# A two-layer perceiver on one core: rotation on turned operands, halves on two engines, roots on ACT, and queries without folding

## The chip, the cores and the metric

The kernel runs on one core of one Trainium2 chip. The metric is device time in microseconds (us) of one execution; lower is better. TensorE is PE (its weight loads are PEld), VectorE is DVE, ScalarE is ACT, GpSimd is POOL, and SyncE (SP) issues most transfers.

## The reference

64 latent rows of width 128 pass through six layers, each added to the latents after a plain layer norm; two of them attend to a context of 6272 rows.

```python
x = x + _L0_xattn_ref(ctx, ctx, _layernorm(x), ...)   # 1 head over 6272 context rows
x = x + _L0_attn_ref(_layernorm(x), ...)              # own layer norm, 8 heads over 64 rows, scrambled output
x = x + _L0_ffn_ref(_layernorm(x), ...)               # rotation, 16 causal heads, then top 2 of 8 experts
x = x + _L1_xattn_ref(_layernorm(x), ctx, ctx, ...)   # 16 heads of 64 over 6272 context rows
x = x + _L1_attn_ref(_layernorm(x), ...)              # linear attention, 16 heads
x = x + _L1_ffn_ref(_layernorm(x), ...)               # top 2 of 8 experts, GELU
...
out = att.reshape(S, B, D, H).sum(axis=-1).reshape(B, S, D)     # the scrambled output of layer 2
r1 = x1 * cos - x2 * sin                                        # the rotation of layer 3, even and odd columns
r2 = x1 * sin + x2 * cos
```

## The kernel before

There is no planner: each engine has a program of its own, written out by hand, that it runs strictly in order, and the engines meet on semaphores. `step(name)` adds one to an engine's running count, `after(name)` waits for that count, `sig(name)` is a semaphore for one purpose, and `own(ins)` makes DVE wait for its own instruction before it goes on.

The first layer (to about 35 us) loads the context, turns it into `ctxT_hi`/`ctxT_lo` (float16 pairs) and attends with one head. The **middle layers**, the second and third, work on 64 rows, so that nearly each step is one small instruction that waits for another engine. `moments` takes mean and variance on DVE; the inverse root is two POOL instructions (`inverse_root`, L843 and L844: add, then power -0.5); `normed` (L421) applies both. In the second layer the scores of 8 heads lie as 128 rows by 4 heads; after the softmax, `PT2` is their turned copy, `att2` the result on 64 partitions, `turned` (L545) spreads each head over 8 places with a mask, and 8 products with `pick` (L1246) sum them. In the third layer `rope_a`, `rope_b` and `qin` rotate `xf` on DVE, PE turns `xf` (L1257) and `qin` (L1261), products give keys and queries, DVE builds `Kb3`, PE the scores (L1270), DVE maximum and difference (L574, L575), ACT the exponentials (L983), PE turns them (L1276), DVE copies them (L577), and L580 starts on the sums. The experts follow: `top_two`, `wf3`, `exp3`, and products L1313.

For the fourth layer, weights are folded while the middle layers run: `fold4(h)` makes for each of 16 heads two products of 64 x 128 operands (Wq with Wk, Wv with Wp), ACT's `fold_copy` takes both out of PSUM (L956). Places where PE would stand still hold `busy(n, b)`: n products of 512 columns whose results nobody reads. PE runs both kinds in program order, like everything else.

The fourth layer starts with `queries`: one product per head of its folded weights with `xnT4`. `queries4` on ACT turns three groups of heads (`QUERIES`) into `qk_hi` and `qk32`, POOL makes `qk_lo`. For the first group of 128 queries a maximum over all keys is needed first: `first_strips` alternates two strips of 512 keys that ACT copies out (L1034) and DVE compares (`best`), and one that DVE reduces straight from PSUM. The maximum becomes `shiftcols`, PE turns it (`turned_shifts`), DVE scales it (`shift_rows`, L651). Then a loop over 52 positions (8 groups by 6 blocks of keys, and 4 rests) keeps PE in work: `scores4`, DVE adds the shift, ACT makes two exponentials (`ph4` in float16 and `P`), POOL their difference, `weighted_hi` and `weighted_lo` sum. The last two layers are again short steps.

## Time and profile before

| what | value |
|---|---|
| three runs | 276.22, 279.0, 288.43 us; median 279.0 |
| profiled execution, its own time | 273.91 us |
| its span, first to last instruction | 272.1 us |
| mean clock granted to PE | 0.981 |
| busy in the span | PE 258.0 us (95%), DVE 192.7 (71%), ACT 147.1 (54%), POOL 135.9 (50%) |
| chain that ended last | PE 79%, DVE 11%, ACT 3% |

Busy PE includes the filler products, so 95% doesn't say that PE does useful work for 95% of the span. About 1.8 us of the execution lie outside the span.

### The profile page before, as it was taken

To read this page: it belongs to the slowest core of one execution; us is meant where nothing else is said; L and a number is where in the kernel's file an instruction comes from. 1 tells how busy PE (TensorE), PEld (TensorE's weight loads), DVE (VectorE), ACT (ScalarE), POOL (GpSimd) and SP (SyncE) were. 2 spreads that over 40 slices of the span, in tenths; PEclk is the share of its full clock that TensorE was granted. 3 is DMA by queue.
4 is the path that set the end of the run, shared out by engine and by line. 5 is a ranking of instruction groups with operands and counts; after the bars stand their busy time and mean duration, and the time that the engine had idled before them with its cause. 6 is when DMAs were issued, how large, how long until landed. Compare 5 with 4: busy or idle time off the path is not lost.

```text
span 272.1 us, 7788 instructions
## 1 busy us (share of the span) xinstructions
PE 258.0 (95%) x3351; PEld 209.9 (77%) x3351; DVE 192.7 (71%) x425; ACT 147.1 (54%) x300; POOL 135.9 (50%) x97
## 2 busy tenths in 40 slices
PE   7989998999998699999999999999999999999995
PEld 6647856555466499999999998999999999994393
DVE  3897754234538998888988789978888965564444
ACT  2975423231135666664865866866666667771240
POOL 1665010203123566667665899875775866751102
PEclk9999999669999999999999999999999999999999
DMA  7980891000000000000000000000000000000000
GB/s 211 403 264 2 344 364 34 0 0 2 0 0 2 0 2 4 2 2 2 0 4 2 4 2 0 2 2 4 2 2 0 2 2 4 2 2 0 0 4 5
DMA packets 4093, 11.48 MB, mean 42 GB/s; under 512 B 902, under 2 KB 1430, under 8 KB 3803
## 3 DMA queue, kind: packets, MB, share of 16 engines
q1 hardware_dynamic: 3768, 10.71, 11.2%
q8 instruction: 26, 0.43, 0.7%
q10 hardware_dynamic: 290, 0.27, 0.3%
q14 instruction: 9, 0.07, 0.1%
HBM read 10.95 MB, written 0.03 MB: 40 GB/s over the span
## 4 chain that ended last, share of the span: by engine, by line
PE 79%; DVE 11%; ACT 3%; issue 2%; POOL 1%; DMA 1%; ACTq 0%; POOLq 0%; DVEq 0%
PE bank L1077 13%; PE bank L1424 8%; PE bank L1381 8%; PE bank L1409 8%; PE bank L1383 8%; PE bank L1382 8%; PE bank L1411 7%; PE bank L1339 7%; DVE ctxT_lo L455 3%; PE bank L1445 1%; DVE cm L476 1%; DMA x<-in_x 1%; ACT prob L1009 1%; DVE bank L671 1%; DVE cm L637 1%
## 5 line engine op out<-in xcount | busy, mean ns | idle before, releaser
L889 POOL TENSOR_TENSOR prob<-prob 128x1024 f16<-128x1024 f32 (+1 forms) x50 | 102.1, 2044 | 46.7 <-ACT prob L1010 46.6
L1009 ACT ACTIVATE prob<-bank 128x512 f16<-128x512 f32 (+1 forms) x100 | 59.2, 592 | 51.9 <-DVE bank L671 50.4
L671 DVE TENSOR_TENSOR bank<-bank,shift 128x512 f32<-128x512 f32 x96 | 66.3, 698 | 25.1 <-PE bank L1383 23.9
L1381 PE MATMUL bank<-qk_hi,ctxT_hi 128*128 128x128 f16 x388 | 69.9, 220 | 0.8 <-ACT acc L997 0.8
L1383 PE MATMUL bank<-qk_hi,ctxT_lo 128*128 128x128 f16 x388 | 69.9, 220 | 0.0
L1382 PE MATMUL bank<-qk_lo,ctxT_hi 128*128 128x128 f16 x388 | 69.9, 219 | 0.0
L637 DVE TENSOR_REDUCE cm<-bank 128x1 f32<-128x512 f32 (+1 forms) x96 | 58.7, 648 | 3.6 <-PE bank L1339 3.5
L1010 ACT ACTIVATE prob<-bank 128x512 f32<-128x512 f32 (+1 forms) x100 | 59.6, 596 | 0.0
L1409 PE MATMUL bank<-ctx_hi,prob 128*128 128x129 f16 x392 | 49.9, 220 | 2.0 <-ACT prob L1010 2.0
L1411 PE MATMUL bank<-ctx_lo,prob 128*128 128x128 f16 x392 | 49.8, 219 | 0.0
L1411 PEld LDWEIGHTS bank<-ctx_lo,prob 128*128 128x128 f16 x392 | 38.4, 98 | 4.5
L1382 PEld LDWEIGHTS bank<-qk_lo,ctxT_hi 128*128 128x128 f16 x388 | 37.9, 98 | 4.8
L1409 PEld LDWEIGHTS bank<-ctx_hi,prob 128*128 128x128 f16 x392 | 38.3, 98 | 2.6 <-issue 1.8
L1381 PEld LDWEIGHTS bank<-qk_hi,ctxT_hi 128*128 128x128 f16 x388 | 37.9, 98 | 1.6 <-ACT acc L997 1.0
L1383 PEld LDWEIGHTS bank<-qk_hi,ctxT_lo 128*128 128x128 f16 x388 | 37.9, 98 | 0.0
L1339 PE MATMUL bank<-ctxT_hi,qk_hi 128*128 128x512 f16 (+1 forms) x96 | 35.0, 366 | 0.7 <-DVE cm L637 0.6
L1424 PE MATMUL bank<-ctx_hi,prob 128*128 128x129 f16 x392 | 31.3, 220 | 0.0
L1077 PE MATMUL bank<-ctxT_hi,ident 128*128 128x512 f16 x93 | 26.6, 398 | 0.0
L843 POOL TENSOR_SCALAR tiny<-mv 64x1 f32<-64x1 f32 x7 | 1.7, 237 | 49.6 <-DVE mv L417 49.6
L1424 PEld LDWEIGHTS bank<-ctx_hi,prob 128*128 128x128 f16 x392 | 24.9, 98 | 0.5
L956 ACT ACTIVATE big<-bank 128x256 f32<-128x256 f32 x16 | 5.8, 381 | 21.3 <-PE bank L1077 21.1
L1077 PEld LDWEIGHTS bank<-ctxT_hi,ident 128*128 128x128 f16 x93 | 7.9, 101 | 10.8 <-issue 4.8
(356 smaller groups left out, 363.9 us busy)
## 6 DMA issues: line engine op xcount, KB each, us to landing
w<-in_ctx SPq DMA_DIRECT2D x4, 512.0 KB, 7.8
w<-in_w SPq DMA_DIRECT2D x2, 1024.0 KB
ctx<-in_ctx SPq DMA_DIRECT2D x2, 512.0 KB, 5.2
const<-in_const SPq DMA_DIRECT2D x1, 643.0 KB, 9.6
wv<-in_L_attn_Wv SPq DMA_DIRECT2D x1, 512.0 KB, 11.0
w<-in_w SPq DMA_DIRECT2D x2, 256.0 KB, 7.5
ew<-in_ew SPq DMA_DIRECT2D x1, 512.0 KB
w<-in_wq4t SPq DMA_DIRECT2D x1, 512.0 KB, 3.6
```

The costliest lines, as they stand in the source:

```text
L637: v.reduce_max(dst, bank[6 + n % 2][:, 0:width], AX).then_inc(sig("strip_max"), 1)
L671: v.tensor_tensor(o, o, over(shift4[:, g % 4, :], 4), ALU.add).then_inc(sig("shifted4"), 1)
L889: g.tensor_tensor(pl4[:, s, 0:width], P[:, s, 0:width], ph4[:, s, 0:width], ALU.subtract).then_inc(sig("prob4_lo"), 1)
L1009: a.activation(ph4[:, s, at], bank[2 * s + j][:, 0:width], ACT.Exp, scale=SOFT)
L1010: a.activation(P[:, s, at], bank[2 * s + j][:, 0:width], ACT.Exp, scale=SOFT).then_inc(sig("prob4"), 1)
L1077: return mm(o, lhsT, rhs, start=True, stop=True)
L1381: mm(o, ctxT_hi[:, tile, :], qk_hi[:, at], start=(i == 0), stop=False)
L1382: mm(o, ctxT_hi[:, tile, :], qk_lo[:, at], start=False, stop=False)
L1383: ins = mm(o, ctxT_lo[:, tile, :], qk_hi[:, at], start=False, stop=(i == len(tiles) - 1))
L1409: mm(o[:, 0:D + 1], ph4[:, s, a:a + 128], ctx_hi1[:, tile, 0:D + 1], start=(kind == "block" and b == 0 and (g % 2 == 0 or g == GROUPS - 1) ...
L1411: ins = mm(o[:, 0:D], ph4[:, s, a:a + 128], ctx_lo[:, tile, :], start=False, stop=False)
L1424: ins = mm(sums4(p, t)[:, 0:D + 1], pl4[:, s, a:a + 128], ctx_hi1[:, tile, 0:D + 1], start=False, stop=(kind == "rest" and (i == len(todo) ...
```

## The change

- **Roots**: the power on POOL goes. ACT takes a square root (`root(i)`), DVE a reciprocal of it. ACT's functions lie in tables, so `preload_act_table` switches between Sqrt and Exp at hand-placed points: 15 loads in all, against 3 before. The last exponential of the sixth layer moves from ACT to POOL as a power of e.
- **Second layer**: key bias and head mask in one instruction (`Kb2`); the turned exponentials are copied half by DVE and half by ACT; `att2` and `turned` lie on 128 partitions, so that the spread is 2 instructions of 256 columns and `pick` 4 products.
- **Third layer**: `xf` is written with even columns first; PE turns it twice in two orders, and DVE rotates the turned result with three instructions on 128 x 64 that give `qinT` itself. Weight rows are permuted on the host to match. Difference, exponentials and turned copies go in halves, one by DVE, one by ACT; `exp3` in halves too. The mask of a partition's own four experts replaces two instructions.
- **Fourth layer**: only heads 0 and 1 are folded for queries. `first_halves` makes the 14 others' plain queries, ACT spreads them into `heads4`, and `queries` multiplies pairs with `wk4t`; heads 2 to 9 in position 0, heads 10 to 15 in position 3 (`LATE_QUERIES`). The Wv-Wp folding stays, in another order. Strips to copy rotate over three banks. `weighted_hi` waits for the float16 exponentials alone (`prob4_hi`). A POOL memset of 2048 columns (`hz6`) moves into the loop.
- **Transfers**: `wq4t` shrinks to 64 KB and lies in `a0`; `wq4n` (512 KB) is loaded behind it on the same SP queue.

```diff
-            dve.wait_ge(sig("rstd1"), 1)
+            dve.wait_ge(sig("root1"), 1)
+            own(v.reciprocal(tiny[:, 7:8], roots[:, 1:2]))
...
+            v.scalar_tensor_tensor(Kb2[:], over(bank[2][:, 0:64], 4), col("L0_attn_bk"), each(k("head_k2"), 64),
+                                   ALU.add, ALU.mult).then_inc(step("kb2"), 1)
...
+            dve.wait_ge(*after("pt2a_ps"))
+            v.tensor_copy(PT2[:, 0, :], bank[0][:, 0:128]).then_inc(step("pt2"), 1)
...
-            for h in range(0, 8, 4):
-                v.tensor_tensor(turned[:, h:h + 4], heads2[:, h:h + 4, :].unsqueeze(2).broadcast_to([64, 4, 8, 16]),
-                                k("turn", 64).unsqueeze(1).unsqueeze(3).broadcast_to([64, 4, 8, 16]),
+            own(v.tensor_tensor(heads2, attv[:, :, 0:16], each(rd2[:], 16), ALU.mult))
+            for h in range(0, 4, 2):
+                v.tensor_tensor(turned[:, h:h + 2], heads2[:, h:h + 2, :].unsqueeze(2).broadcast_to([128, 2, 8, 16]),
+                                k("turn").unsqueeze(1).unsqueeze(3).broadcast_to([128, 2, 8, 16]),
                                 ALU.mult).then_inc(sig("turned"), 1)
...
-            dve.wait_ge(sig("rstd2"), 1)
-            normed(xf[:], x2[:], 2, tiny[:, 9:10], "xf")
...
+            dve.wait_ge(sig("root2"), 1)
+            own(v.reciprocal(tiny[:, 9:10], roots[:, 2:3]))
+            even_odd = x2[:].rearrange("p (i two) -> p two i", two=2)
+            v.tensor_scalar(xf[:, 0:128].rearrange("p (two i) -> p two i", two=2), even_odd, mv[:, 2, 0:1], tiny[:, 9:10],
+                            ALU.subtract, ALU.mult)
+            v.tensor_scalar(xf[:, 128:192], even_odd[:, 0, :], mv[:, 2, 0:1], tiny[:, 9:10],
+                            ALU.subtract, ALU.mult).then_inc(step("xf"), 1)
             dve.wait_ge(*after("qinT_ps"))
-            v.tensor_copy(qinT[:], bank[0][:, 0:64]).then_inc(step("qinT"), 1)
+            v.tensor_tensor(rope_a[:], bank[1][:, 0:64], k("cos"), ALU.mult)
+            own(v.tensor_tensor(rope_b[:], bank[0][:, 0:64], k("sin"), ALU.mult))
+            v.tensor_tensor(qinT[:], rope_a[:], rope_b[:], ALU.add).then_inc(step("qinT"), 1)
...
+            for half, name in enumerate(("s3a", "s3b")):
+                at = slice(4 * half, 4 * half + 4)
+                v.tensor_tensor(s3v[:, at], sview[:, at], each(mx3[:, at], 64), ALU.subtract).then_inc(step(name), 1)
+            dve.wait_ge(*after("pt3a_ps"))
+            v.tensor_copy(PT3[:, 0:2, :].rearrange("p c q -> p (c q)"), bank[0][:, 0:256]).then_inc(step("pt3"), 1)
...
-            inverse_root(tiny[:, 15:16], tiny[:, 14:15], mv[:, 5, 1:2], 1e-5, "rstd5")
+            g.memset(heads4, 0.0).then_inc(sig("heads4_zero"), 1)
+            pool.wait_ge(*after("x3"))
...
             for n in range(LAST - 1):
+                if n == LATE_QUERIES + 1:
+                    query_lo(2)
...
+                if n == SPLIT - 3:
+                    pool.wait_ge(sig("qk4_ps"), 3)
+                    g.memset(hz6[:], 0.0).then_inc(sig("hz6_zero"), 1)
...
+            pool.wait_ge(*after("d6"))
+            g.tensor_tensor(d6[:, 1:2], euler[:], d6[:, 0:1], ALU.pow).then_inc(sig("e6"), 1)
...
+            def root(i, scale=1.0, e=0):
+                act.wait_ge(*after(f"mv{i}"))
+                a.activation(roots[:, i:i + 1], mv[:, i, 1:2], ACT.Sqrt, bias=eps[0:64, e:e + 1], scale=scale).then_inc(
+                    sig(f"root{i}"), 1)
...
+            a.preload_act_table(ACT.Sqrt)
...
+            def fold_copy(*parts):
...
+                for i in parts:
+                    act.wait_ge(sig("fold4_ps"), i + 1)
+                    if i in (2, 3):
+                        a.activation(a4[:, i - 2, :], bank[4 + i][:, 0:128], ACT.Copy).then_inc(sig("fold4"), 1)
+                    else:
+                        first = 4 * (i // 4)
+                        a.activation(v4_pairs[:, first:first + 4, i % 2, :],
+                                     bank[6 + i % 2][:, :].rearrange("p (h d) -> p h d", h=4),
+                                     ACT.Copy).then_inc(sig("fold4"), 1)
+            root(1, 1.0 + 1e-5, 1)
+            a.preload_act_table(ACT.Exp)
...
-            fold_copy(3, 4, 5, 6, 7, 8, 9)
+            act.wait_ge(*after("pt2b_ps"))
+            a.activation(PT2[:, 1, :], bank[2][:, 0:128], ACT.Copy).then_inc(sig("pt2b"), 1)
+            a.preload_act_table(ACT.Sqrt)
+            fold_copy(0)
+            root(2)
...
+            a.preload_act_table(ACT.Exp)
+            fold_copy(2, 3)
...
+            a.preload_act_table(ACT.Sqrt)
+            for half, name in enumerate(("exp3a_ps", "exp3b_ps")):
+                act.wait_ge(*after(name))
...
+            root(5)
+            a.preload_act_table(ACT.Exp)
...
+            act.wait_ge(sig("heads4_ps"), 1)
+            act.wait_ge(sig("heads4_zero"), 1)
+            for half in range(2):
+                at = slice(64 * half, 64 * half + 64)
+                a.activation(heads4[at, :, at], bank[2][at, 0:448].rearrange("p (j t) -> p j t", j=7),
+                             ACT.Copy).then_inc(sig("heads4"), 1)
+            queries4(1)
...
+                if n == LATE_QUERIES:
+                    queries4(2)
...
+            a.preload_act_table(ACT.Sqrt)
             turned_copy(PAIRS - 1)
+            root(6)
+            a.preload_act_table(ACT.Exp)
...
+            a.preload_act_table(ACT.Sqrt)
+            act.wait_ge(*after("mv6e"))
+            a.activation(ve6[:, 0, :], mv6[:, :, 1], ACT.Sqrt, bias=eps[:, 2:3]).then_inc(sig("root6e"), 1)
...
+            def fold4(*places):
...
+                        head = slice(64 * (n - 8), 64 * (n - 8) + 64)
+                        one(bank[n - 2][:, 0:128], wq4t[head, :], wk4t[head, 0, :]).then_inc(sig("fold4_ps"), 1)
...
+                    first, odd, j = 4 * (n // 10), (n - n // 10 * 10) // 4, (n - n // 10 * 10) % 4
+                    if n in (10, 14):
+                        pe.wait_ge(sig("fold4"), 3 + odd)
+                    head = slice(64 * odd, 64 * odd + 64)
+                    ins = one(bank[6 + odd][:, 128 * j:128 * j + 128], wv4t[head, first + j, :], wp4t[head, first + j, :])
+                    if j == 3:
+                        ins.then_inc(sig("fold4_ps"), 1)
...
+            fold4(3)
+            busy(4, 5)
+            for h in range(4):
+                if h % 2 == 0:
+                    pe.wait_ge(sig("turned"), h // 2 + 1)
+                ins = mm(bank[2][0:64, 0:128], k("pick")[:, 64 * h:64 * h + 64],
+                         turned[:, h, :, :].rearrange("p b g -> p (b g)"), start=(h == 0), stop=(h == 3))
             ins.then_inc(step("o2_ps"), 1)
-            fold4(7, 8, 9)
+            fold4(4, 5)
...
+            nc.tensor.transpose(bank[1][:, 0:64], xf[:, 0:128], ident[0:64, 0:64])
+            nc.tensor.transpose(bank[0][:, 0:64], xf[:, 64:192], ident[0:64, 0:64]).then_inc(step("qinT_ps"), 1)
+            nc.tensor.transpose(bank[2][:, 0:64], xf[:, 0:128], ident[0:64, 0:64]).then_inc(step("xfT_ps"), 1)
+            busy(2, 3)
...
+            fold4(6, 7)
+            busy(5, 3)
+            for half in range(2):
...
+            busy(1, 3)
...
-            fold4(15)
...
+            fold4(8, 9)
             busy(4, 4)
...
-            busy(18, 3)
+            fold4(10, 11, 12, 13)
+            busy(3, 3)
+            fold4(14, 15, 16, 17)
+            busy(7, 3)
...
+                    o = bank[QUERY_BANKS[j]][:, at:at + (64 if h < 2 else 128)]
+                    if h < 2:
+                        ins = one(o, a4[:, h, :], xnT4[:])
+                    else:
+                        ins = one(o, wk4t[:, h // 2, :], heads4[:, h // 2 - 1, :])
+                ins.then_inc(sig("qk4_ps"), 1)
+            def first_halves(*js):
+                for j in js:
+                    ins = one(bank[2][:, 64 * j - 64:64 * j], wq4n[:, j, :], xnT4[:])
+                if js[-1] == 7:
+                    ins.then_inc(sig("heads4_ps"), 1)
...
-                        pe.wait_ge(sig("prob4"), units_before(n) + i // 4 + 1)
+                        pe.wait_ge(sig("prob4_hi"), units_before(n) + i // 4 + 1)
...
-            queries(1, 2, 3, 4, 5)
...
-            first_strips(0)
...
+            strip_scores(1, 0, 8)
+            copied_strip(0)
+            copied_strip(1)
+            strip_scores(2, 0, 9)
+            copied_strip(2)
+            first_halves(1, 2)
+            strip_scores(3, 0, 10)
+            copied_strip(3)
+            copied_strip(4)
+            strip_scores(4, 0, 11)
+            copied_strip(5)
+            copied_strip(6)
+            first_halves(3, 4)
+            copied_strip(7)
+            first_halves(5, 6, 7)
+            pe.wait_ge(sig("first_copied"), 8)
...
+                    pe.wait_ge(sig("heads4"), 2)
+                    queries(1, 2, 4, 6, 8)
+                    turned_shifts(0)
                     continue
...
+                if n == LATE_QUERIES:
+                    pe.wait_ge(sig("qk4_32"), 2)
+                    queries(2, 10, 12, 14)
+                if n == LATE_QUERIES + 4:
+                    pe.wait_ge(sig("qk4_lo"), 3)
...
 QUERIES = ((0, 128), (128, 640), (640, 1024))
```

## Rows read from the trace of the kernel before

**Rows 1.** The page, part 2: clock granted to PE, 40 equal slices, tenths.

```profile
PEclk9999999669999999999999999999999999999999
```

**Rows 2.** Stretches: length, PE, PEld, DVE, ACT, POOL busy (count), PEclk, DMA, GB/s.

```profile
38.00:49.00 11.00, 9.82 (x76) 7.34 (x77) 5.14 (x15) 4.51 (x13) 0.78 (x3) 1.00 0.34 95
...
49.10:59.30 10.20, 10.02 (x30) 4.64 (x28) 3.82 (x10) 1.52 (x5) 0.75 (x2) 0.50 0.00 0
...
170.00:240.00 70.00, 70.00 (x1127) 65.73 (x1125) 53.84 (x98) 47.94 (x97) 48.72 (x25) 1.00 0.01 2
```

**Rows 3.** Timeline (start us, us, engine, line): a root on POOL, and its reader.

```profile
47.54 0.21 POOL L843 TENSOR_SCALAR tiny<-mv 64x1 f32<-64x1 f32 x1 [10.85 <-DVE mv L417]
...
47.84 0.56 POOL L844 TENSOR_TENSOR tiny<-tiny,halfpow 64x1 f32<-64x1 f32 x1
...
48.51 0.34 DVE L421 TENSOR_SCALAR xf<-x,mv,tiny 64x128 f32<-64x128 f32 x1 [1.06 <-POOL tiny L844]
...
70.29 0.16 DVE L611 RECIPROCAL sum<-sum 128x1 f32<-128x1 f32 x1
```

**Rows 4.** Timeline of ACT in the last layer: a table load and what follows.

```profile
261.32 1.28 ACT L1069 ACT_TABLE_LOAD   x1
...
262.62 0.20 ACT L1069 ACTIVATE d<-d 128x1 f32<-128x1 f32 x1
```

**Rows 5.** Timeline of the second layer, DVE and PE.

```profile
36.80 0.34 DVE L421 TENSOR_SCALAR xn<-x,mv,tiny 64x128 f32<-64x128 f32 x1 [0.51 <-POOL tiny L861]
...
40.74 0.42 DVE L533 TENSOR_TENSOR ctx<-bank,mx 128x256 f32<-128x256 f32 x1
...
43.91 1.28 DVE L545 TENSOR_TENSOR acc<-att,const 64x512 f32<-64x512 f32 x2
...
44.65 1.96 PE L1246 MATMUL bank<-acc,const 64*64 64x128 f32 x16 [0.68 <-DVE acc L545]
...
46.65 0.28 DVE L549 TENSOR_TENSOR x<-x,bank 64x128 f32<-64x128 f32 x1 [1.45 <-PE bank L1246]
```

**Rows 6.** Timeline of the third layer, from rotation to softmax, DVE and PE.

```profile
53.53 0.22 DVE L565 COPY qinT<-bank 128x64 f32<-128x64 f32 x1 [3.22 <-PE bank L1261]
...
54.58 0.28 DVE L567 TENSOR_SCALAR KT<-bank,cols 128x64 f32<-128x64 f32 x1 [0.82 <-PE bank L1077]
...
56.04 1.91 PE L1270 MATMUL bank<-prob,Q 128*128 128x512 f32 x2
...
57.99 0.69 DVE L574 TENSOR_REDUCE mx<-bank 128x8 f32<-128x512 f32 x1 [2.21 <-PE bank L1270]
...
62.97 0.25 DVE L580 RECIPROCAL rd<-bank 64x16 f32<-64x16 f32 x1 [1.20 <-PE bank L1077]
...
69.58 1.02 PE L1307 MATMUL bank<-ew,y3T 128*128 128x512 f32 x2
```

**Rows 7.** Timeline of the third layer's end: PE, PEld and ACT.

```profile
64.69 0.52 PEld L1077 LDWEIGHTS bank<-w 64*128 64x128 f32 x4 [0.17 <-issue]
...
67.58 0.27 PE L1299 MATMUL bank<-const,y 64*128 64x64 f32 x1
...
70.63 0.60 ACT L988 ACTIVATE prob<-bank 128x512 f32<-128x512 f32 x1 [0.83 <-PE bank L1307]
...
72.83 4.06 PE L1077 MATMUL bank<-ctxT_hi,ident 128*128 128x512 f16 x18
...
76.85 0.27 PE L1319 MATMUL bank<-const,xn 64*128 64x64 f32 x1
```

**Rows 8.** Timeline of the fourth layer's start: ACT and DVE.

```profile
79.30 1.08 ACT L1034 ACTIVATE ctx<-bank 128x512 f16<-128x512 f32 x2 [0.72 <-PE bank L1363]
...
84.19 1.12 ACT L1034 ACTIVATE ctx<-bank 128x512 f16<-128x512 f32 x2
...
88.22 0.29 DVE L651 TENSOR_SCALAR shift<-bank 128x128 f32<-128x128 f32 x1 [0.40 <-PE bank L1347]
```

**Rows 9.** Timeline of PE at the fifth layer's start.

```profile
249.98 0.27 PE L1524 MATMUL bank<-const,xn 64*128 64x64 f32 x1 [0.23 <-DVE xn L421]
```

More of the change, by code:

```diff
@@ L175, in build @@
         w4 = sb("w4", [128, 4, 8, D])
-        wq4t, wk4t, wv4t, wp4t = (w4[:, i] for i in range(4))
+        wq4n, wk4t, wv4t, wp4t = (w4[:, i] for i in range(4))
         w5 = sb("w5", [128, 4, D])
@@ L436, in _ @@
             moments(x0[:], 0, "mv0")
-            dve.wait_ge(sig("rstd0"), 1)
+            dve.wait_ge(sig("root0"), 1)
+            own(v.reciprocal(tiny[:, 0:1], roots[:, 0:1]))
             normed(xn[:], x0[:], 0, tiny[:, 0:1], "xn1")
@@ L621, in _ @@
                                        ALU.subtract, ALU.mult))
-            dve.wait_ge(sig("rstd4"), 1)
+            dve.wait_ge(sig("root4"), 1)
+            own(v.reciprocal(tiny[:, 13:14], roots[:, 4:5]))
             dve.wait_ge(sig("x2b"), 1)
@@ L628, in _ @@
             moments(x3[:], 5, "mv5")
-            dve.wait_ge(sig("rstd5"), 1)
+            dve.wait_ge(sig("root5"), 1)
+            own(v.reciprocal(tiny[:, 15:16], roots[:, 5:6]))
             normed(xn[:], x3[:], 5, tiny[:, 15:16], "xn4")
@@ L788, in _ @@
             moments(x5[:], 7, "mv7")
-            dve.wait_ge(sig("rstd7"), 1)
+            dve.wait_ge(sig("root7"), 1)
+            own(v.reciprocal(tiny[:, 5:6], roots[:, 7:8]))
             normed(xt6[:], x5[:], 7, tiny[:, 5:6], "xt6")
@@ L817, in _ @@
             dve.wait_ge(*after("mv6e"))
-            v.tensor_scalar(ve6[:, 0, :], mv6[:, :, 1], 1e-6, None, ALU.add).then_inc(step("ve6"), 1)
             for e in range(4):
@@ L1008, in exponentials @@
                     at = slice(512 * j, 512 * j + width)
-                    a.activation(ph4[:, s, at], bank[2 * s + j][:, 0:width], ACT.Exp, scale=SOFT)
+                    a.activation(ph4[:, s, at], bank[2 * s + j][:, 0:width], ACT.Exp, scale=SOFT).then_inc(
+                        sig("prob4_hi"), 1)
                     a.activation(P[:, s, at], bank[2 * s + j][:, 0:width], ACT.Exp, scale=SOFT).then_inc(
@@ L1051, in _ @@
                     a.activation(w16_hi[:, e, :], w16[:, e, :], ACT.Copy).then_inc(sig("w16_hi"), 1)
+            a.preload_act_table(ACT.Sqrt)
             turned_copy(PAIRS - 1)
+            root(6)
+            a.preload_act_table(ACT.Exp)
             act.wait_ge(*after("kmin5"))
@@ L1057, in _ @@
             a.activation(tq5[:, 2, :], tq5[:, 0, :], ACT.Exp).then_inc(sig("qexp5"), 1)
+            a.preload_act_table(ACT.Sqrt)
+            root(7)
             a.preload_act_table(ACT.Gelu)
@@ L1067, in _ @@
                     sig("hz6"), 1)
-            act.wait_ge(*after("d6"))
-            a.activation(d6[:, 1:2], d6[:, 0:1], ACT.Exp).then_inc(sig("e6"), 1)
+            a.preload_act_table(ACT.Sqrt)
+            act.wait_ge(*after("mv6e"))
+            a.activation(ve6[:, 0, :], mv6[:, :, 1], ACT.Sqrt, bias=eps[:, 2:3]).then_inc(sig("root6e"), 1)
         @block.tensor
@@ L1216, in _ @@
             fold4(0)
+            busy(1, 5)
             pe.wait_ge(*after("xd2"))
```

366 lines of the change are left out of this document (161 added, 205 removed), and 12 rows, old and new, of the table STEPS.

## Prediction

> **What bounds the kernel now.** I read first the clock line of the page [rows 1]. It is at 9 throughout but for two slices, 8 and 9, about 54 to 68 us, so the middle layers hold a stretch in which PE was slowed. The windows give its edges [rows 2]: clock 1.00 in 38 to 49 us, which is 2.4 GHz, and 0.50 in 49.1 to 59.3, which is 1.2 GHz. The same view shows the fourth layer's loop, 170 to 240 us: PE 70.00 of 70, DVE 53.84, ACT 47.94, POOL 48.72. There PE alone sets the time, and faster work elsewhere buys nothing. The loop lies between the shift at 88.51 and the fifth layer's transpose at 249.98 [rows 8, 9]; the change can earn only before it and behind it, apart from the PE work that it takes out of the loop or puts in.
>
> Ahead of the loop busy shares mislead, since PE runs folding and fillers there. So I read the timeline, what each small step waited for. Two kinds of limit show. In the first an engine hands over to another: DVE waits 1.06 for POOL's root [rows 3], PE waits 0.68 for `turned` and DVE 1.45 for the picks [rows 5]. In the second PE's queue is last: the transposes of y3 at 67.58 and xn at 76.85 show no wait, they came straight behind fillers [rows 7], so whatever becomes ready sooner waits for PE's order. At the fourth layer's start it is ACT's copies: 0.72 wait for PE, then 1.08 for two [rows 8].
>
> **Roots.** On POOL a root is 0.21 + 0.56 with a gap, and 1.06 us of waiting for DVE [rows 3]. After, ACT takes a Sqrt; the trace has none, the nearest ACT instruction of such size takes 0.20 [rows 4]. Then a DVE reciprocal, 0.16 for 128x1 [rows 3], and hand-overs as in the rows, 0.04 to 0.1 each. About 0.5 replaces 1.06, so 0.55 where nothing else is late. Bounds for the Sqrt: 0.1 to 0.6 (an ACT instruction of 512 columns [rows 7]), which makes the gain 0.15 to 0.65; I take 0.20 because the tile has one column. The first root gains nothing, as that layer waits for the context. At root 1, DVE waited only 0.51, until then it was busy itself [rows 5]: 0.3.
>
> **Table loads** are the price: 15 against 3. The one switch of the trace takes 1.28, and the next Exp starts 0.02 later [rows 4]: 1.30. Most of the new ones stand where ACT waits (it is busy 4.51 of 11.00 and 1.52 of 10.20 us [rows 2]), so I cost them at nothing; the cover is ACT's wait for DVE's moments. Three lie close to the path: ahead of the `exp3` copies, ahead of `qk_hi`, ahead of the last GELU. In full each would be 1.30. The row supports a switch without a tail. The Trainium skill speaks against the change here: "ScalarE: Activation LUTs", section "What ACT_TABLE_LOAD costs", puts about 1.38 us of drain behind each load of 1.28, 2.66 a switch, and "Rules for kernel authors" asks to finish one set before the next. The trace agrees on the load and shows no drain; by the skill's price the three exposed places would give 271.2 in place of my forecast.
>
> **Second layer.** Two `turned` of 128x256 instead of 64x512: the nearest row is 0.42 for 128x256 [rows 5], against 0.64. The picks are 16 records of 0.1225 (1.96) and become 8, 0.98. Before, from 43.91 to the addition at 46.65 is 2.74 [rows 5]. After: 0.42, 0.1 hand-over, first pair 0.49, second pair 0.49, 0.04, about 1.55 with nothing in PE's way; PE holds a fold (0.26) and four fillers (0.222 each [rows 7]) ahead of it, 1.15 that begin before the spread and end with the first one, so I take 1.64: gain 1.1. Halving the copy of `PT2` over two engines gives 0.25 (a 128x256 DVE copy of 0.42 becomes 128x128 on each, 0.29 as in rows 8, less a hand-over; bounds 0 to 0.3). Bias and mask in one instruction drop about 0.28 and make one slower: 0.1 (bounds -0.1 to 0.3). With root 1, **1.75**.
>
> **Rotation.** Before, from 46.65 to the keys at 54.58 is 7.93 [rows 5, 6], the fold products, the two turns and the copy all behind one another, DVE waiting 3.22 for PE. After, from the same point DVE has 0.28 for the addition, some 0.5 of moments (the add at 46.65 to the root at 47.54 [rows 3, 5]), the root 0.5, two writings of `xf` (0.34 and less; strided, so up to 0.47 each): 1.9. PE has two folds 0.52, a bias, the causal mask and a filler, about 2.0 by the records of rows 6 and 7. The two are level. Then the turns 0.35, three DVE steps on 128x64 at 0.22 each [rows 6] 0.65, the key product and its hand-over 0.4: 3.4. Gain **4.5** at full clock. If PE still runs at 1.2 GHz, its terms double: gain 2.6.
>
> **Keys to softmax.** 54.58 to 57.99 is 3.41, 1.91 of which are the two products of scores at half clock; the same shape at full clock takes 1.02 [rows 6]. With 1.0 for `Kb3` and the first wait, that leaves 2.05: gain **1.35**, nothing if the clock stays down. From the maximum to L580 is 4.98 [rows 6]. Halves let the second half's turns be two instead of four (about 0.45 at the slow clock), the copy be shared (0.3), the value products begin early (0.2), the exponentials overlap (0.07): gain **1.0**, bounds 0.3 to 1.6.
>
> **Experts.** Folding is moved here: eight products of 0.26 and ten fillers of 0.222 replace 18 fillers (4.06 in all [rows 7]), 4.3 against 4.0, and xn's transpose came straight from them: -0.3. The y3 transpose also comes behind folds and fillers, so roots 3, 4 and 5 bring 0.06. `exp3` in halves, 0.39 for 0.60, earns 0.1 if its table load (1.30) is over by then. Sum **-0.15**.
>
> **Fourth layer's start.** 76.85 to 88.51 is 11.66 [rows 7, 8]. The copies on ACT last from 79.30 to 85.31, 6.0 for eight of about 0.54 that make 4.4; with three banks ACT should rarely wait, 4.25. The head-wise queries leave this stretch: seven plain products instead, that fill PE beside copies. A spread of 64x448 on ACT (nearest row 128x512, 0.54 to 0.60 [rows 7, 8]) comes behind the copies; its reader is the `heads4` wait on PE in position 0, behind which queue the queries, `turned_shifts` and all the loop, so that it costs 0 if PE has scores in front of it and 0.6 if not. I take 0.25 and **2.0**, bounds 0 to 3.
>
> **Loop and tail.** Queries of heads 10 to 15, three products of 0.27, enter a loop that PE fills: **-0.8**. The earlier `prob4_hi` wait gives nothing there. The memset on POOL delays `pl4`, but POOL is busy 48.72 of 70 [rows 2]: 0, at worst 1.8 once, as long as DVE's and ACT's work of that width. At the fifth layer PE waited 0.23 for xn [rows 9], which limits root 6; root 7 ends behind fillers. **0.3**. The DMA of 64 KB more ahead of `wk4t` costs nothing, as its first reader stands in the third layer and the queues are idle there (0.00 in 49.1 to 59.3 [rows 2]); up to 0.5 if it is late.
>
> **Sum.** 1.75 + 4.5 + 1.35 + 1.0 - 0.15 + 2.0 - 0.8 + 0.3 = 9.95. The profiled execution took 273.91, so 263.96. The three runs lie 2.3 (lowest) and 5.1 (median) above it; I add 3.7, between them: **267.7**.
>
> **Rivals.** (B) The clock falls all the same. Before it fell, PE was busy for 9.82 of 11.00 us [rows 2], much of it with folding of 64 rows and small picks, and the change leaves small products and waits in place. Against it: the stretch gets shorter and folds are put where it idles. Price: 1.9 of the rotation, 1.35 of the scores, 0.5 of the softmax, 3.75 in all: 271.5. (C) A switch of tables costs twice its row, which the single row cannot exclude when the next instruction is of another kind: 1.30 more at three places, less 0.4 of slack, 3.5: 271.2. (D) PE's queue stays last in the third layer: the folds moved there are as long as what they follow, as at 67.58 and 76.85, where no wait was left [rows 7]. Then only the second layer, the start, loop and tail count, 1.75 + 2.0 - 0.8 + 0.3 = 3.25: 274.4. (E) Slower: the table loads stand on the path. ACT runs in order, so a load ahead of a root also delays every copy behind it; all twelve further ones exposed are 15.6, and the time is 283.3. It overtakes the gain from the eighth exposed load on (9.95 / 1.30 = 7.7). Against it: ACT's idle time in the middle [rows 2].
>
> **How the numbers follow.** Forecast 0.58, B 0.18, C 0.06, D 0.11, E 0.07. Runs of this kernel tell about 2% from no change, 5.6 us: faster means under 273.4, slower over 284.6. Faster: nearly all of the forecast, most of B and C, a third of D, 0.77; slower: the upper half of E, 0.04; the rest, 0.19, is within. The range, 260.5 to 276: the lower end is the sum with the start at 3, the softmax at 1.6 and all roots in full, and the lower offset; the upper end takes in B, C and D. E and the tails left out are under 2 in 10.
>
> **What would show it.** The clock line without its two low slices; about 1.6 from `turned` to x2, 3.4 from there to the key product's reader; score products 1.02; DVE waiting about 0.3 for ACT's root; ACT's copies in 4.3 without waits; a load of 1.28 ended before each root is wanted; the loop of the same length but for 0.8. Wrong would be: roots that wait for a load, PE at half clock up to the experts, transposes behind folds that no longer wait for anything, PE waiting for `heads4`.

## The result, and the profile after

The changed kernel takes 266.63 us in the median of four runs (264.84 to 266.76); the kernel before 277.61 (274.65 to 288.43). The ratio is 0.9665, with a 95% interval of 0.9581 to 0.9749. In a later comparison it was 0.9809 (0.9659 to 0.9959), which is below 1 but doesn't exclude a gain of under 2%. The ratios leave out every run more than 1.5% above the fastest of its kernel in that comparison; of those counted of the kernel before, in the later one, one lasts 272.32 us with a mean granted clock of 0.994, one 274.49 with 0.981, one 276.19 with 0.974.

The profiled execution took 266.57 us, its span is 264.8. The page's clock line, which had two slices at 6 [rows 1], has none:

```profile
PEclk9999999999999999999999999999999999999999
```

The windows over the same stretches as before [rows 2] (length, busy us with count of PE, PEld, DVE, ACT, POOL, then the granted clock):

```profile
38.00:49.00 11.00, 10.73 (x62) 6.22 (x61) 5.27 (x19) 5.06 (x9) 0.00 (x0) 1.00 0.61 204
49.10:59.30 10.20, 9.97 (x59) 4.95 (x57) 4.82 (x15) 5.27 (x9) 0.89 (x2) 1.00 0.00 0
170.00:240.00 70.00, 69.37 (x1102) 64.80 (x1100) 51.37 (x94) 47.16 (x93) 44.95 (x22) 1.00 0.01 2
```

The middle stretch runs at 1.00, and ACT, which was busy 1.52 us in it, now is for 5.27: table loads, and exponentials and copies in halves. (The same microseconds hold more stages than before: they reach from xf to behind the softmax, before they ended at the maximum.) In the loop PE still has next to no pause.

The timeline of DVE, one row for each stage's end. They answer to [rows 3, 5, 6, 8]; behind each start stands the idle time and who ended it:

```profile
38.65 0.34 DVE L422 TENSOR_SCALAR xn<-x,mv,tiny 64x128 f32<-64x128 f32 x1
...
45.66 0.76 DVE L549 TENSOR_TENSOR acc<-att,const 128x256 f32<-128x256 f32 x2
47.57 0.28 DVE L553 TENSOR_TENSOR x<-x,bank 64x128 f32<-64x128 f32 x1 [1.15 <-PE bank L1304]
...
48.81 0.15 DVE L559 RECIPROCAL tiny<-roots 64x1 f32<-64x1 f32 x1 [0.43 <-ACT roots L922]
49.01 0.34 DVE L561 TENSOR_SCALAR xf<-x,mv,tiny 64x128 f32<-64x128 f32 x1
...
50.56 0.22 DVE L568 TENSOR_TENSOR qinT<-rope_a,rope_b 128x64 f32<-128x64 f32 x1
51.31 0.75 DVE L570 SCALAR_TENSOR_TENSOR prob<-bank,cols,const 128x512 f32<-128x512 f32 x1 [0.53 <-PE bank L1126]
...
53.52 0.69 DVE L578 TENSOR_REDUCE mx<-bank 128x8 f32<-128x512 f32 x1 [1.25 <-PE bank L1328]
...
57.27 0.25 DVE L586 RECIPROCAL rd<-bank 64x16 f32<-64x16 f32 x1 [1.20 <-PE bank L1126]
...
71.75 0.22 DVE L639 COPY xnT<-bank 128x64 f32<-128x64 f32 x1 [1.85 <-PE bank L1388]
...
80.71 0.29 DVE L658 TENSOR_SCALAR shift<-bank 128x128 f32<-128x128 f32 x1 [0.40 <-PE bank L1426]
```

The reader sees that DVE waits 0.43 for ACT's root where it waited 1.06 for POOL's, that the picks come as one block of 1.15 of waiting, that the keys are built 3.74 after x2's start, and that one new wait has grown: 1.85 for PE ahead of `xnT4`. PE and ACT say why (answering to [rows 4, 7, 8]):

```profile
45.48 1.04 PE L1126 MATMUL bank<-ctxT_hi,ident 128*128 128x512 f16 x4
46.45 1.09 PE L1304 MATMUL bank<-acc,const 128*64 128x128 f32 x8
...
52.38 1.10 PE L1328 MATMUL bank<-prob,Q 128*128 128x512 f32 x2
...
61.67 0.27 PE L1362 MATMUL bank<-const,y 64*128 64x64 f32 x1
...
65.92 1.06 PE L1379 MATMUL bank<-prob 128*64 128x128 f32 x8 [0.32 <-ACT prob L1018]
...
69.83 1.69 PE L1126 MATMUL bank<-ctxT_hi,ident 128*128 128x512 f16 x7
71.45 0.27 PE L1388 MATMUL bank<-const,xn 64*128 64x64 f32 x1
```

```profile
44.68 1.28 ACT L987 ACT_TABLE_LOAD   x1
45.97 0.60 ACT L971 ACTIVATE big<-bank 128x512 f32<-128x512 f32 x1
48.42 0.29 ACT L922 ACTIVATE roots<-mv,eps 64x1 f32<-64x1 f32 x1 [1.85 <-DVE mv L418]
...
64.09 1.28 ACT L1015 ACT_TABLE_LOAD   x1
65.39 0.66 ACT L1018 ACTIVATE prob<-bank 128x256 f32<-128x256 f32 x2
...
69.36 1.28 ACT L1023 ACT_TABLE_LOAD   x1
70.65 1.08 ACT L971 ACTIVATE big<-bank 128x512 f32<-128x512 f32 x2
...
73.76 4.12 ACT L1071 ACTIVATE ctx<-bank 128x512 f16<-128x512 f32 x8 [0.58 <-PE bank L1440]
```

The turn of xn at 71.45 stands straight behind seven fillers, though xn was ready at 69.90. The picks at 46.45 stand behind four. The load at 64.09 holds `exp3`'s copies until 65.39, and PE waits 0.32 for them. A load takes 1.28, and the instruction behind it starts at most 0.02 later at these places.

The table takes each stage as the difference of two starts in DVE's timeline (its last row ends with x6). "Folds late" is an experiment on the kernel before (before_folds_late_2), "no fillers" one on the changed kernel. The predicted column holds the terms of the sum; the second layer's 1.45 covers two rows, and the experts' -0.15 one that ends 0.3 us later here than in the prediction.

| stage | before | folds late | after | no fillers | predicted gain | gain |
|---|---|---|---|---|---|---|
| x1 to xn (root 1) | 1.95 | 1.95 | 1.64 | 1.63 | 0.3 | 0.31 |
| xn to the spread | 7.11 | 7.12 | 7.01 | 7.42 | 1.45 | 0.10 |
| spread to x2 | 2.74 | 2.73 | 1.91 | 2.49 | | 0.83 |
| x2 to the key product's reader | 7.93 | 4.79 | 3.74 | 5.67 | 4.5 | 4.19 |
| that reader to the maximum | 3.41 | 2.23 | 2.21 | 3.36 | 1.35 | 1.20 |
| maximum to the sums' reciprocal | 4.98 | 4.71 | 3.75 | 4.79 | 1.0 | 1.23 |
| reciprocal to `xnT4` | 14.19 | 17.58 | 14.48 | 14.44 | -0.15 | -0.29 |
| `xnT4` to the scaled shift | 11.06 | 11.06 | 8.96 | 10.95 | 2.0 | 2.10 |
| shift to x4 | 159.41 | 160.33 | 159.96 | 159.96 | -0.8 | -0.55 |
| x4 to the end | 22.24 | 22.24 | 21.88 | 21.88 | 0.3 | 0.36 |
| sum | 235.02 | 234.74 | 225.54 | 232.59 | 9.95 | 9.48 |

### The profile page after: what moved, and what is told of

Its sections match the earlier page's. It is cut to its first block, busy times and chain, and to the rows that moved or that the text cites. A ratio compares the mean times of both kernels' runs of the same rounds, so it can differ in the third digit from the quotient of the medians.

```text
span 264.8 us, 7752 instructions
## 1 busy us (share of the span) xinstructions
PE 254.0 (96%) x3329; PEld 208.4 (79%) x3329; DVE 190.2 (72%) x429; ACT 164.5 (62%) x317; POOL 129.6 (49%) x82
## 4 chain that ended last, share of the span: by engine, by line
PE 82%; DVE 10%; ACT 4%; DMA 2%; issue 1%; SPq 0%; ACTq 0%
PE bank L1126 12%; PE bank L1457 8%; PE bank L1500 8%; PE bank L1459 8%; PE bank L1458 8%; PE bank L1485 8%; PE bank L1487 7%; PE bank L1418 7%; DVE ctxT_lo L460 2%; DMA ctx<-in_ctx 2%; PE bank L1521 2%; DVE bank L678 1%; ACT ctx L1071 1%; DVE cm L481 1%; DVE cm L644 1%
## 5 line engine op out<-in xcount | busy, mean ns | idle before, releaser
L1126 PE MATMUL bank<-ctxT_hi,ident 128*128 128x512 f16 x100 | 27.8, 382 | 0.0
L922 ACT ACTIVATE roots<-mv,eps 64x1 f32<-64x1 f32 x8 | 2.4, 295 | 15.8 <-DVE mv L418 15.8
```

Of the source, the lines that this page charges most:

```text
L1126: return mm(o, lhsT, rhs, start=True, stop=True)
```

## The experiments

**The two kernels once more.** No edit.

before_again: 

> The kernel before, unchanged, one look. In the first trace the first layer's result x1 started at 34.85 us and PE's clock stood at 0.50 from 49.1 to 59.3. Theory: the half clock is part of this kernel's middle layers and shows again, at about the same place, with the score products of the third layer at 0.9 to 1 us each for 512 columns instead of 0.5. Rival: it came by chance, the clock line stays at 9 and the stretch from the second layer's sum (x2) to the keys is then near 6 instead of 7.93. For the first layer: if its length is set by the kernel, x1 starts within 0.3 of 34.85; if by the landing of the context, it moves by a microsecond or two.

after_again: 

> The changed kernel, unchanged. Theory: 266 to 267 in the rounds, ratio to the kernel before 0.96 to 0.97, clock 1.00 through the middle layers, and from x1 on the stages last as in the first trace within 0.3. The first trace lost 2.16 us ahead of x1 (37.01 against 34.85): if that belongs to the change, x1 starts again near 37; if to the landing of the context and to PE's speed in the first 10 us, it lies anywhere from 35 to 37.

Measured: the kernel before took 278.37 us; its clock fell at the same place as in the first trace, and a second time behind it:

```profile
PEclk9999999575799999999999999999999999999999
```

Up to the sums' reciprocal its stages are those of the first trace within 0.11; the second fall makes the way from there to `y3T` 8.53 long instead of 4.92.

The changed kernel took 264.99, 267.40, 269.05 and 270.83 us, at mean clocks of 1.00, 0.987, 0.987 and 0.975. The expected clock of 1.00 and 266 to 267 us, ratio 0.96 to 0.97, did not come: its clock falls too in some runs, only for less long than that of the kernel before (0.927 to 0.994 in fifteen runs of this comparison). The trace is of the 264.99 us. It repeats every stage of the first within 0.01, and its first layer ends at 35.40 instead of 37.01. Over the thirteen traces with a full clock in the first 20 us, x1 starts at 34.84 to 37.13, with values near both ends in kernels of either kind, so the 2.16 us of the first trace don't belong to the change. They go with PE's first products: where the first eight turns of the context took 1.04 to 1.09 us, x1 starts at 34.84 to 35.54 (eight traces), where they took 1.92 to 1.97, at 36.64 to 37.13 (five).

**Only fillers added to the kernel before.**

```diff
             fold4(5, 6)
+            busy(3, 5)
...
-            fold4(7, 8, 9)
+            fold4(7)
+            busy(2, 5)
+            fold4(8)
+            busy(2, 5)
+            fold4(9)
```

> The kernel before with seven more filler products, three ahead of the picks and two each behind the folding of heads 7 and 8, so PE has 1.5 us more to do and nothing less. Theory that the clock alone is worth 3.75 us: if the fillers hold it at 1.00 from 49 to 59, the keys come about 1.5 sooner (filler cost 0.6 taken off), the score products drop from 1.91 to 1.02, and the whole is 2 to 3.5 us shorter, ratio 0.988 to 0.993. Rival, PE's queue is what counts: the fillers lengthen it and the time rises by 0.5 to 1.5 whatever the clock. If the clock falls all the same, the fillers didn't reach its cause, and the time rises by 1.

Measured: 271.79 to 274.53 us in the eight counted runs, their clock 0.993 or 1.00; ratio 0.9967 (0.9906 to 1.0029). The traced execution was one whose clock fell elsewhere (8 to 20 us and behind 66), so only its middle is read:

```profile
52.00:66.00 14.00, 13.13 (x78) 7.74 (x79) 6.03 (x16) 4.46 (x12) 1.64 (x4) 0.99 0.01 1
66.00:78.00 12.00, 12.00 (x29) 5.34 (x28) 3.97 (x20) 0.78 (x3) 2.69 (x3) 0.50 0.00 0
```

There it is 0.99, the key product's reader comes 6.88 behind x2 instead of 7.93, the maximum 2.23 behind it instead of 3.41, the reciprocal 4.77 behind that instead of 4.98. So 2.44 us came back in the middle by products whose results nobody reads, which is the theory's direction and size; in the whole the interval does not tell it from no change, so the 2 to 3.5 us expected there did not come.

**Only the order of folding moved, in the kernel before.**

```diff
-            fold4(5, 6)
+            busy(5, 5)
...
-            fold4(7, 8, 9)
+            busy(2, 5)
...
-            busy(18, 3)
+            fold4(11, 12, 13, 14, 15)
+            busy(6, 3)
```

The folds of heads 5 to 10 take the places between, and ACT's copies follow their order.

> The kernel before with its folding later: heads 5 to 9 don't fold ahead of the picks and the rotation, where fillers of 512 columns stand now, heads 11 to 15 fold behind the experts in place of 12 of the 18 fillers there. Nothing else of the change is in it. Theory (clock and queue of PE make up about half of the gain of the middle): the clock stays at 1.00, the turn of xf comes 1 to 1.5 sooner, the keys 2 sooner, the maximum 3 sooner, and the last folds cost up to 1 at the end: 2 to 4 us shorter, ratio 0.986 to 0.993. Rival, the rotation on turned operands and the halves do all of it: within 1 us of the kernel before.

Measured: 282.98 us, ratio 1.0265 (1.005 to 1.048): longer, though the interval doesn't put it clearly beyond 2%. The middle did what was expected (its stages are those of the next run); the end did not:

```profile
76.66 1.80 POOL L872 MEMSET w<- 128x2048 f32 x1 [12.24 <-PE bank L1078]
78.43 0.22 POOL L843 TENSOR_SCALAR tiny<-mv 64x1 f32<-64x1 f32 x1
```

```profile
79.39 0.34 DVE L624 SCALAR_TENSOR_TENSOR x<-zb,tiny,x2b 64x128 f32<-64x128 f32 x1 [4.88 <-POOL tiny L844]
```

POOL's memset waits for the last fold, and root 4 stands behind it in POOL's order: DVE waits 4.88. The changed kernel has that memset in its loop. So it was moved there too:

```diff
-            pool.wait_ge(sig("fold4_ps"), H4)
-            g.memset(hz6[:], 0.0).then_inc(sig("hz6_zero"), 1)
...
+            pool.wait_ge(sig("fold4_ps"), H4)
...
+                if n == SPLIT - 3:
+                    g.memset(hz6[:], 0.0).then_inc(sig("hz6_zero"), 1)
```

> The kernel before with its folding later, as in the run before, and with the memset of 2048 columns on POOL moved into the loop, since it waited for the last folds ahead of root 4 and held that root back by 4.2 us. Theory: up to the sums' reciprocal the stages last as in that run (x2 to the keys' mask 5.1, then 1.9, then 4.7), the root 4 wait is back at 0.7, and the whole is 3 to 5 us shorter than the kernel before when that one's clock falls for 10 us, if its own clock holds; where its own clock falls behind the folds at 60 to 70 us, it is level with it. Rival: something else than the memset held root 4, and the wait of 4.88 stays.

Measured: 272.54 to 276.46 us in the counted runs, ratio 0.9955 (0.9879 to 1.0032). The wait for root 4 is 0.66. Its column in the table is the cleanest reading of the study: at a clock of 1.00 the kernel before needs 4.79, 2.23 and 4.71 where it needed 7.93, 3.41 and 4.98, with none of the changed operations in it but the moved memset. Then its own clock falls, and once more at the start of the loop:

```profile
PEclk9999999996899799999999999999999999999999
48.40:60.20 11.80, 10.65 (x65) 5.99 (x65) 5.94 (x16) 3.30 (x9) 1.64 (x4) 1.00 0.00 1
62.00:74.00 12.00, 11.76 (x44) 5.59 (x44) 4.97 (x22) 1.59 (x5) 1.15 (x3) 0.72 0.00 0
```

Up to `xnT4` it takes 17.58 against 14.19. Most of these 3.4 us are the clock; about 0.4 is PE's order, as the turn of xn comes at 77.44 behind the moved folds, with xn ready at 77.00. The loop is 0.92 longer; in the run before, with the memset still ahead of it and a fall there as well, it was 0.85. The whole is level with the kernel before, as the second half of the expectation had it.

**Fillers out of the changed kernel.** All of them between the first layer and the fourth are left out; the folds stay.

```diff
+            filler, busy = busy, lambda n, b: None
             def fold4(*places):
...
+            busy = filler
             queries(0, 0, 1)
```

> The changed kernel with every filler product between the first layer and the fourth left out (the folds stay): some 60 products of 0.22 us less on PE. Theory (the fillers hold the clock, and the clock is what the middle layers gained most from): the clock falls to 0.50 for 10 to 20 us between 40 and 80, and the whole is 2 to 6 us slower than the changed kernel. Rival (PE's queue is last at the turned x3 and elsewhere): the transposes of y3 and xn come 0.5 and 1.5 earlier, and it is 1 to 3 us faster, with or without a fall of the clock.

Measured: 271.60 to 274.17 us in the counted runs, against 264.84 to 266.76 with them; ratio to the kernel before 0.9912 (0.9855 to 0.997).

```profile
36.00:40.00 4.00, 2.24 (x11) 1.60 (x11) 1.89 (x7) 2.03 (x4) 0.00 (x0) 0.84 0.99 400
40.00:44.00 4.00, 3.55 (x18) 2.22 (x16) 1.66 (x6) 1.81 (x3) 0.00 (x0) 0.50 0.64 118
44.00:48.00 4.00, 3.72 (x15) 2.99 (x14) 1.74 (x7) 1.06 (x3) 0.00 (x0) 0.50 0.00 0
48.00:76.00 28.00, 23.05 (x95) 15.26 (x94) 11.09 (x43) 12.78 (x25) 2.18 (x4) 0.62 0.00 1
76.00:80.00 4.00, 3.67 (x13) 2.11 (x14) 1.78 (x4) 2.13 (x6) 0.43 (x1) 0.57 0.00 0
```

PE goes to half clock at 39 us, returns only for parts of the stretch from 48 to 76, and ends 7.05 us later from x1 on. Every changed operation is in this kernel; without the fillers 2.43 of the 9.48 are left. Of the 7.05 lost, 4.12 lie between x2 and the sums' reciprocal and 1.99 at the fourth layer's start. The loss is larger than the 2 to 6 expected, and the rival's gain at the transposes shows (9.16 instead of 9.77 from `y3T` to `xnT4`) and is far smaller.

**Roots back on POOL in the changed kernel.** Roots 1 to 7, so that 11 loads and 7 reciprocals go.

```diff
-            own(v.reciprocal(tiny[:, 9:10], roots[:, 2:3]))
...
-            a.preload_act_table(ACT.Sqrt)
             fold_copy(0)
-            root(2)
...
+            pool_root(2, 9)
```

> The changed kernel with roots 1 to 7 on POOL again (add, then power), without their reciprocals and without 11 of the 15 table loads. Theory (the roots' gain is small, as only roots 1, 2 and 6 stand on the path, and the loads are hidden): DVE waits 1.06 instead of 0.43 for root 2, x1 to x2 and x2 to the keys together 0.6 to 0.9 longer, the third layer's end unchanged as PE's queue is last there, the last two layers 0.3 longer: 0.9 to 1.3 us slower than the changed kernel. Rival: the 11 loads of 1.28 stand on the path in part, and without them it is 1 us faster or more.

Measured: 265.31 us (265.14 to 265.54), ratio 0.9634 (0.9514 to 0.9754), which doesn't tell it from the changed kernel. The trace does, by stages: 0.31, 0.29 and 0.29 longer at roots 1, 2 and 6, and 0.36 shorter from `y3T` to `xnT4`; from x1 on 226.05 against 225.54.

```profile
60.45 0.27 PE L1350 MATMUL bank<-const,y 64*128 64x64 f32 x1
...
64.30 1.09 PE L1367 MATMUL bank<-prob 128*64 128x128 f32 x8
...
69.86 0.27 PE L1376 MATMUL bank<-const,xn 64*128 64x64 f32 x1
```

```profile
62.76 0.36 ACT L1014 ACTIVATE prob<-bank 128x256 f32<-128x256 f32 x1
```

Without the load, `exp3`'s first copy begins 2.31 behind the turn of y3 instead of 3.72, the experts' products 3.85 instead of 4.25, and as PE's queue is last to xn, all behind them comes as much sooner. Theory and rival both hold a part: the roots are worth 0.9 on the path, one load takes 0.36 of it back.

**Halves undone in the third layer's softmax.**

```diff
-            for half, name in enumerate(("s3a", "s3b")):
-                at = slice(4 * half, 4 * half + 4)
-                v.tensor_tensor(s3v[:, at], sview[:, at], each(mx3[:, at], 64), ALU.subtract).then_inc(step(name), 1)
+            v.tensor_tensor(s3v, sview, each(mx3[:], 64), ALU.subtract).then_inc(step("s3"), 1)
...
```

> The changed kernel with the third layer's difference, exponentials and turned copies whole again, one of 512 columns each. Theory: from the maximum to the sums' reciprocal it takes 4.7 us instead of 3.75, as in the kernel with folds moved (4.71 at full clock), so 0.95 slower, and nothing of that is hidden. Rival: the wait for PE's products takes most of the halves' gain, then it is 0.3 or less.

Measured: 267.35 us (265.57 to 269.08 in the counted runs). The maximum to the reciprocal is 4.71 instead of 3.75, the stages behind it are unchanged: 0.96, all of it on the path. (This trace lost 1.4 us more at 38 us, where its clock fell for a moment.)

**Two banks instead of three at the fourth layer's start.**

```diff
-                if i >= 3:
+                if i >= 2:
...
-FIRST_BANKS = (4, 5, 1, 4, 5, 1, 4, 1)
+FIRST_BANKS = (4, 5, 4, 5, 4, 5, 4, 5)
```

> The changed kernel whose eight copied strips of the fourth layer's start use two banks in turn, as in the kernel before, with all else as it is. Theory (three banks are what keeps ACT from starving): ACT's copies last 5.3 to 6.0 us instead of 4.12, from xnT4 to the scaled shift 10.2 to 10.8 instead of 8.96, so 1.2 to 1.8 slower. Rival (the queries that were taken out of this stretch made the gain, and ACT is fed by two banks as well): less than 0.4 slower.

Measured: 267.13 us (266.95 to 268.06).

```profile
73.56 1.68 ACT L1071 ACTIVATE ctx<-bank 128x512 f16<-128x512 f32 x3 [0.58 <-PE bank L1440]
75.47 2.77 ACT L1071 ACTIVATE ctx<-bank 128x512 f16<-128x512 f32 x5 [0.23 <-PE bank L1440]
```

ACT's eight copies take 4.68 instead of 4.12, with one wait of 0.23, and from `xnT4` to the shift it is 9.50 instead of 8.96: 0.54. That is below the theory's 1.2 and above the rival's 0.4; by far the larger part of the 2.10 has another source.

**Fewer fillers in the changed kernel.** Seven less ahead of the turn of xn, and a folded copy of ACT between two roots:

```diff
-            busy(7, 3)
             pe.wait_ge(*after("xn4"))
...
             root(4)
+            fold_copy(4)
             root(5)
             a.preload_act_table(ACT.Exp)
-            fold_copy(4, 5)
+            fold_copy(5)
```

> The changed kernel without the seven fillers ahead of the turn of xn in the fourth layer, and with the first of the two last folded copies on ACT between roots 4 and 5. Theory (that turn came straight behind fillers, 1.5 us after xn was ready): DVE's copy of the turned xn waits 0.4 instead of 1.85, ACT's first queries follow at once, 1.3 to 1.5 us faster from x1 to the shift. Rival 1: ACT is next, with the table load behind root 5 and a copy of 0.54, then 0.5 to 1.0. Rival 2: without the fillers the clock falls behind the folds and 1 to 3 us are lost.

Measured: 264.29 us (263.60 to 266.51), ratio 0.9549 (0.9493 to 0.9605).

```profile
68.79 0.22 DVE L639 COPY xnT<-bank 128x64 f32<-128x64 f32 x1 [0.36 <-PE bank L1388]
```

The wait of 1.85 is 0.36, and from `y3T` to `xnT4` it is 8.29 instead of 9.77. The clock is 0.999 or 1.00 in four of six runs, 0.986 in two.

Nine more (`busy(6, 5)` to 4, `busy(4, 5)` to 2, `busy(3, 1)` to 2, `busy(4, 4)` to 2, `busy(9, 5)` to 7):

> The changed kernel without those seven and without nine more fillers, two ahead of the turned exponentials and two ahead of the picks of the second layer, one ahead of the scores of the third, two ahead of the turn of y3, two ahead of the turn of the sixth layer's input: each a place where the turn or product began later than its input was ready. Theory (PE's queue alone): 2.4 to 3.1 us faster than the changed kernel from x1 to the end, at a clock of 1.00. Rival (the fillers hold the clock): it falls in the middle layers in most runs, and the time is level with the changed kernel or up to 5 us above.

Measured: 264.90 us (262.29 to 265.34), ratio 0.9516 (0.9454 to 0.9577). The second layer's two stages are 0.70 shorter, as PE's queue had it; but in four of six runs the clock is 0.986 or 0.987:

```profile
54.00:58.00 4.00, 3.88 (x29) 2.30 (x27) 2.01 (x9) 2.29 (x4) 0.58 (x1) 1.00 0.00 0
58.00:65.00 7.00, 7.00 (x23) 4.28 (x21) 2.72 (x14) 3.98 (x9) 0.27 (x1) 0.52 0.01 2
65.00:70.00 5.00, 4.95 (x33) 3.27 (x32) 2.26 (x9) 2.11 (x5) 0.45 (x1) 0.99 0.00 0
```

It falls at 58 us, where PE has the small bias products, the two folds and now two fillers instead of four; from `y3T` to `xnT4` the trace takes 10.61 instead of 8.29. So the four of the second layer were left out without the other five:

> The changed kernel without the seven fillers ahead of the turn of xn (and the folded copy moved, as in that run) and without four of the second layer, two ahead of the turned exponentials and two ahead of the picks. In the run without sixteen the second layer was 0.7 us shorter by these four, the other five brought nothing that lasted, and the clock fell at 58 us, among the small products ahead of the experts, in four of six runs. Theory (the fillers that hold the clock are those ahead of the experts, and they stand here again): clock 0.999 or 1.00 in at least four of six runs, 0.7 faster than without seven alone at full clock, median 262.9 to 263.6. Rival (any filler less in the middle brings the fall): 0.987 in most runs, median 265 or more.

Measured: 264.35 us (262.17 to 265.86), ratio 0.9532 (0.9468 to 0.9597). The middle is as expected, 0.71 shorter up to `xnT4` than without seven, at a clock of 1.00 from 40 to 72 us. But four of six runs have 0.992, and the trace shows where:

```profile
238.30:242.50 4.20, 4.20 (x13) 1.33 (x12) 1.85 (x9) 1.58 (x2) 0.45 (x1) 0.62 0.00 0
242.50:247.50 5.00, 4.92 (x23) 1.98 (x22) 2.60 (x11) 1.85 (x3) 0.00 (x0) 0.97 0.00 0
```

The fall is at the fifth layer's start, some 170 us behind the last of the edits. It takes 1.44 us from x4 to x5 (9.24 against 7.80). Whether the edits have a part in it, or it comes to this kernel by chance, stays open; the expected median of 262.9 to 263.6 did not come. All three have lower medians than the changed kernel had, and lower ratios to the kernel before, but the intervals overlap with its own, and among them the times don't tell which is best.

## Why the prediction was right, and where it wasn't

**The sum** of the terms was 9.95 and came out as 9.48 from x1 to the end. **The time** of 267.7 against 266.63 owes its nearness in part to luck, to two further amounts that the working had wrong and that cancel. The first layer was taken as unchanged; in the profiled execution it ended 2.16 us later, with the slow first products that some traces of either kernel show. And 3.7 was added for runs that stand above the profiled one; of the changed kernel's first four runs the others lie from 1.73 below it to 0.19 above. Carrying the distance over was the step that failed there. It isn't gone for good: in the later comparison, whose profiled run had a short first layer and a clock of 1.00, the other three lie 2.41 to 5.84 above it. What a profiled run leaves out depends on its own clock and first layer, and can't be taken from another kernel's.

The prediction also puts the two low slices of the clock line at 54 to 68 us. Slices of 6.8 us put the eighth and ninth at 47.6 to 61.2, as its own windows have it (49.1 to 59.3). No term rests on that reading.

**Rival B** (the clock falls all the same) did not come in the profiled run; in three of the four later runs the clock fell in part (0.975 to 0.987). Its price of 3.75 was of the right size for the stretch it was worked out for: fillers alone brought 2.44 there in the kernel before, after their own cost, and leaving them out of the changed kernel took 4.12. But the working laid too little of its gains to the clock and PE's order. Between x2 and the reciprocal the change gained 6.62 (16.32 to 9.70); the moved folds alone, at full clock, 4.59 (16.32 to 11.73). What rotation on turned operands, the root and the halves add to that is 2.03: 1.05 up to the key product's reader, 0.02 to the maximum, 0.96 in the softmax. The prediction gave the rotation 4.5 and laid 1.9 of it to the clock; the number nearly held, but clock and order of PE together are 3.14 of the 4.19. These shares hold for this order of adding: without fillers, mostly at half clock, the changed kernel takes 5.67 up to the reader against 7.93, still 2.26 less, so the two overlap.

**Roots.** Hidden at 3, 4 and 5 as predicted. The exposed ones, 1, 2 and 6, gain 0.29 to 0.31, which for root 2 is half of the 0.55 in the working. A Sqrt takes 0.29 where the row taken for it has 0.20 [rows 4], and PE had a filler to end before the turn of `xf`. The loads were hidden but for one: `exp3`'s, predicted to earn 0.1, costs 0.36. Rival C is refuted by the trace: behind none of the five loads shown or read at 44.68, 56.38, 60.26, 64.09 and 69.36 does the next instruction start more than 0.02 late. The drain in the Trainium skill ("ScalarE: Activation LUTs", section "What ACT_TABLE_LOAD costs") is not behind these loads. All five are followed by a copy, the one in the kernel before by an Exp [rows 4]; no load here has a Sqrt ready behind it, so for that the traces are silent. Rival E is refuted by the run with roots on POOL: taking 11 loads away gained 0.36 at one place, and no other stage got shorter.

**Second layer.** 0.93 instead of 1.45 for the copies, masks and picks. The step that failed is the cover: 1.64 for the picks had PE free with the first spread, while four fillers ran on to 46.45; and the halved `PT2` copy gained 0.10 because six fillers stood ahead of the turns. The run without eleven fillers shows both, 6.61 and 1.60.

**Start of the fourth layer.** 2.10 for 2.0, but the reason given was mostly wrong: three banks make 0.54 of it. What was read as ACT starving for want of a bank was in part ACT's own work. These lines of the kernel before stand between the two of [rows 8]:

```profile
80.79 1.08 ACT L1034 ACTIVATE ctx<-bank 128x512 f16<-128x512 f32 x2 [0.40 <-PE bank L1363]
82.27 1.08 ACT L1034 ACTIVATE ctx<-bank 128x512 f16<-128x512 f32 x2 [0.40 <-PE bank L1363]
83.24 0.61 ACT L996 ACTIVATE qk_hi<-bank 128x512 f16<-128x512 f32 x1
83.72 0.62 ACT L997 ACTIVATE acc<-bank 128x512 f32<-128x512 f32 x1
```

Of the 6.01 for the eight copies 0.80 are two waits for PE, which had 10 products of queries between the strips, and 0.95 (83.24 to 84.19) the `qk_hi` and `qk32` of the second group. After, the copies take 4.12 with neither, 1.89 of the 2.10. That what the banks don't give comes from the moved queries is read from these lines; it was not tried by itself.

**Loop.** -0.55 for -0.8, by two amounts that the working didn't have. From the shift to x4 PE's busy time rose from 156.33 to 157.96 us: the queries of heads 10 to 15 are 0.83 of that, as predicted, and the rest goes with 24 more records of score products, which before ran ahead of the shift. PE's waits fell from 3.0 to 2.0, as 2.0 for ACT's second exponentials became 0.3 for the first. The earlier `prob4_hi`, costed at nothing, fits that, but was not tried by itself. The memset is hidden: POOL idles 0.23 behind it.

**Rival D** was half there: PE's queue is last at the turns of y3 and xn, as [rows 7] had shown, and 1.5 us stood there to be had; but in the rotation it was not, where a filler kept the turn of `xf` for 0.23.

## What to carry to other kernels

Where small steps of several engines make a chain, read the granted clock before the waits: here the order of PE's filling work was worth more than any single rewrite of a step, and the same rewrites without it kept a quarter of their gain. A filler is paid for where the product behind it is ready first, so compare the start of each product with the readiness of its operand, take the fillers from there one place at a time, and look at the clock of several runs each time. An instruction that waits for something late (the memset here) or is long (a table load) belongs behind all short steps in its engine's order that don't need it.

## What the runs showed of the hardware that was not expected

- The changed kernel's stages repeat within 0.01 us in its two traces, both at a clock of 1.00, while the whole differs by several microseconds: nearly all of it is the clock and the first layer (x1 at 34.84 to 37.13).
- In the first 10 us PE's products can last longer at a granted clock that the rows give as 1.00: the first eight turns of the context took 1.04 us in the kernel before and 1.97 in the changed one. It is no matter of the kernel: the changed one's second trace has 1.09, the kernel before with moved folds 1.92 and 1.97.
- A fall costs about a third of a microsecond for each at half clock in the kernel before: its mean clocks of 0.994, 0.981 and 0.974 make 3.2, 10.4 and 14.3 us at 1.2 GHz (an estimate: twice the missing share of the span), and the spans are 270.5, 272.7 and 274.4. It is rough, as the first layer alone differs by up to 2.3 us.
